# A graph-attention and expert block on one core: normed rows turned in duplicate, projections in two row halves

## The diff under test

The first norm writes its rows twice, side by side, as the second norm did already, so that turning them fills all 128 partitions: channels in partitions 0 to 63 and again in 64 to 127. `wq` lies in the lower half of `wqk` and `wk` in the upper; `wv` and `wgat` are loaded into both halves. A query product reads the lower half, its key product the upper, and they alternate; v and node products alternate between the halves, the first four tiles in one bank and the last four in another. ScalarE copies queries and keys by chunks of 512 columns, so that the first scores wait for the first chunk alone. From the second quarter on, the pair of one-hots that stood behind the first two scores on TensorE, and behind the first norm on VectorE, is placed ahead of the first norm's end on both. Both list parts of a quarter now stand behind the first norm on VectorE; one stood ahead of it.

```diff
-WEIGHTS = 27
+WEIGHTS = 29
-        wq = sb("wq", [C, P])
-        wk = sb("wk", [C, P])
-        wv = sb("wv", [C, C])
+        wqk = sb("wqk", [P, P])
+        wq, wk = wqk[0:C, :], wqk[C:P, :]
+        wv = sb("wv", [P, C])
-        wgat = sb("wgat", [C, GF])
+        wgat = sb("wgat", [P, GF])
-        trans = wide[2][0:C, :]
+        trans = wide[2][:, :]
...
@@ TensorE, quarter
                 if with_experts:
                     expert(q - 1, 2)
-                else:
-                    hist_pair(next(pairs))
+                hist_pair(next(pairs))
                 pe.wait_ge(ln_ready, 2 * q + 1)
-                transposes(cen).then_inc(ln_t_raw, 1)
+                transposes(cen2[:, :, :, :].rearrange("p t s c -> p t (s c)"), P).then_inc(ln_t_raw, 1)
...
-                for to, w, made in ((0, wq, q_raw), (2, wk, k_raw)):
-                    for c in range(2):
-                        ins = mm(bank(to + c), w[:, :], trans[:, c * BK:(c + 1) * BK], start=True, stop=True)
-                    ins.then_inc(made, 1)
-                if with_experts:
-                    pe.wait_ge(moe_ready, STEPS * q)
-                for t in range(QT):
-                    ins = mm(bank(6)[:, t * C:(t + 1) * C], trans[:, t * P:(t + 1) * P], wv[:, :], start=True, stop=True)
+                for c in range(2):
+                    for half, w in enumerate((wq, wk)):
+                        ins = mm(bank(2 * c + half), w, trans[half * C:(half + 1) * C, c * BK:(c + 1) * BK],
+                                 start=True, stop=True)
+                    ins.then_inc(qk_raw, 1)
+                for t in range(QT // 2):
+                    for half in range(2):
+                        rows_h = slice(half * C, (half + 1) * C)
+                        at = half * QT // 2 + t
+                        ins = mm(bank(4 + half)[:, t * C:(t + 1) * C], trans[rows_h, at * P:(at + 1) * P], wv[rows_h, :],
+                                 start=True, stop=True)
                 ins.then_inc(v_raw, 1)
...
-                pe.wait_ge(q_ready, q + 1)
-                pe.wait_ge(k_ready, q + 1)
+                pe.wait_ge(qk_ready, 2 * q + 1)
                 scores(0)
-                pe.wait_ge(v_ready, q + 1)
+                pe.wait_ge(qk_ready, 2 * q + 2)
                 for u in range(AU):
                     if u + 1 < AU:
                         scores(u + 1)
+                    if u == 1:
+                        pe.wait_ge(v_ready, q + 1)
+                        if with_experts:
+                            pe.wait_ge(moe_ready, STEPS * q)
                     if u >= 1:
                         attend(u - 1)
-                    if u == 0:
+                    if u == 0 and not with_experts:
                         hist_pair(next(pairs))
...
-                for t in range(QT):
-                    ins = mm(bank(1)[:, t * GF:(t + 1) * GF], ztrans[0:C, t * P:(t + 1) * P], wgat[:, :], start=True, stop=True)
+                for t in range(QT // 2):
+                    for half in range(2):
+                        rows_h = slice(half * C, (half + 1) * C)
+                        at = half * QT // 2 + t
+                        ins = mm(bank(half)[:, t * GF:(t + 1) * GF], ztrans[rows_h, at * P:(at + 1) * P], wgat[rows_h, :],
+                                 start=True, stop=True)
                 ins.then_inc(h_raw, 1)
@@ ScalarE, quarter
-                op(trans, bank(2, 2)[0:C, :], ACT.Copy).then_inc(ln_t_ready, 1)
+                op(trans, bank(2, 2), ACT.Copy).then_inc(ln_t_ready, 1)
...
-                act.wait_ge(q_raw, q + 1)
-                op(q_sb, bank(0, 2), ACT.Copy).then_inc(q_ready, 1)
-                act.wait_ge(k_raw, q + 1)
-                op(k_sb, bank(2, 2), ACT.Copy).then_inc(k_ready, 1)
+                for c in range(2):
+                    act.wait_ge(qk_raw, 2 * q + c + 1)
+                    at = slice(c * BK, (c + 1) * BK)
+                    op(q_sb[:, at], bank(2 * c), ACT.Copy)
+                    op(k_sb[:, at], bank(2 * c + 1), ACT.Copy).then_inc(qk_ready, 1)
@@ VectorE, layernorm: both norms now write the rows twice
-                if twice:
-                    shape = [P, QT, 2, C]
-                    v.tensor_tensor(cen2[:, :, :, :], ...).then_inc(ln_ready, 1)
-                else:
-                    v.tensor_tensor(cen[:, :, :], cen[:, :, :], over(lrow[:, 3, :], C), ALU.mult).then_inc(ln_ready, 1)
+                shape = [P, QT, 2, C]
+                v.tensor_tensor(cen2[:, :, :, :], ...).then_inc(ln_ready, 1)
@@ VectorE, quarter
                 v.tensor_tensor(beta[:, :, :], beta[:, :, :], over(srow[:, 2, :], POOLED), ALU.mult).then_inc(beta_ready, 1)
+                hist_pair(next(pairs))
+                dve.wait_ge(t1_ready, q + 1)
+                layernorm(link, 2 * q + 1, t1[:, :, :])
                 if first:
                     hist_pair(next(pairs))
-                if lists:
-                    lists[0][0](*lists[0][1:])
-                dve.wait_ge(t1_ready, q + 1)
-                layernorm(link, 2 * q + 1, t1[:, :, :])
-                hist_pair(next(pairs))
-                if lists:
-                    lists[1][0](*lists[1][1:])
+                for make, which in lists:
+                    make(which)
```

More of the change, by code:

```diff
@@ L246, in build @@
          s_raw, s_centred, s_exp, beta_ready, beta_t_raw, beta_t_ready, x1_raw, t1_ready,
-         var_ready, std_ready, ln_ready, ln_t_raw, ln_t_ready, q_raw, k_raw, v_raw, q_ready, k_ready, v_ready,
+         var_ready, std_ready, ln_ready, ln_t_raw, ln_t_ready, qk_raw, v_raw, qk_ready, v_ready,
          scores_raw, peak_ready, prob_ready, prob_t_raw, prob_t_act, prob_t_dve, y_raw, y_ready, rprow_ready, scale_ready,
@@ L257, in build @@
             "s_raw s_centred s_exp beta_ready beta_t_raw beta_t_ready x1_raw t1_ready "
-            "var_ready std_ready ln_ready ln_t_raw ln_t_ready q_raw k_raw v_raw q_ready k_ready v_ready "
+            "var_ready std_ready ln_ready ln_t_raw ln_t_ready qk_raw v_raw qk_ready v_ready "
             "scores_raw peak_ready prob_ready prob_t_raw prob_t_act prob_t_dve y_raw y_ready rprow_ready scale_ready "
@@ L309, in _ @@
                 (aw[0:CH, :], a["a_wT"]), (aw[CH:, :], a["a_b"]), (gamma[:, :], a["gamma"].to_broadcast([C, 1])),
-                (wv[:, :], a["wqkv"][:, 2 * C:3 * C]),
-                (wgat[:, :], a["wgat"]), (w1[:, :, :], a["w1"]), (b1[:, :], a["b1T"]),
+                (wv[0:C, :], a["wqkv"][:, 2 * C:3 * C]), (wv[C:P, :], a["wqkv"][:, 2 * C:3 * C]),
+                (wgat[0:C, :], a["wgat"]), (wgat[C:P, :], a["wgat"]), (w1[:, :, :], a["w1"]), (b1[:, :], a["b1T"]),
                 (w2[:, :, :], a["w2"].rearrange("e h c -> h e c")),
@@ L316, in _ @@
             loads += [(gatp[:, i, :], a[n].to_broadcast([P, GF])) for i, n in enumerate(("b_gat", "ln_gamma", "ln_beta"))]
-            loads += [(w[:, :].rearrange("c (h d) -> c h d", h=HEADS)[:, :, 0:HS],
+            loads += [(w.rearrange("c (h d) -> c h d", h=HEADS)[:, :, 0:HS],
                        a["wqkv"][:, i * C:(i + 1) * C].rearrange("c (h d) -> c h d", h=HEADS))
@@ L347, in _ @@
             g = nc.gpsimd
-            g.memset(wq[:, :], 0.0)
-            g.memset(wk[:, :], 0.0)
+            g.memset(wqk[:, :], 0.0)
             g.memset(wp[:, :], 0.0)
@@ L750, in quarter @@
                 act.wait_ge(ln_t_raw, 2 * q + 1)
-                op(trans, bank(2, 2)[0:C, :], ACT.Copy).then_inc(ln_t_ready, 1)
+                op(trans, bank(2, 2), ACT.Copy).then_inc(ln_t_ready, 1)
                 if with_experts:
                     moe_copy(q - 1, 3)
-                act.wait_ge(q_raw, q + 1)
-                op(q_sb, bank(0, 2), ACT.Copy).then_inc(q_ready, 1)
-                act.wait_ge(k_raw, q + 1)
-                op(k_sb, bank(2, 2), ACT.Copy).then_inc(k_ready, 1)
+                for c in range(2):
[3 more added lines that the diff above has]
+                    op(k_sb[:, at], bank(2 * c + 1), ACT.Copy).then_inc(qk_ready, 1)
                 act.wait_ge(v_raw, q + 1)
-                op(v_sb[:, :, :, 0:HS], bank(6).rearrange("p (t h d) -> p t h d", h=HEADS, d=HS), ACT.Copy)\
+                op(v_sb[:, :, :, :].rearrange("p (b t) h d -> p b (t h) d", b=2)[:, :, :, 0:HS],
+                   bank(4, 2).rearrange("p (b k) -> p b k", b=2)[:, :, 0:QT // 2 * C].rearrange("p b (t d) -> p b t d", d=HS),
+                   ACT.Copy)\
                     .then_inc(v_ready, 1)
@@ L1001, in hist_pair, with layernorm @@
                     ins.then_inc(onehot_ready, 1)
-            def layernorm(link, number, x, twice=False):
+            def layernorm(link, number, x):
                 link(v.tensor_reduce(lrow[:, 0, :], x, AX.X, ALU.add))
@@ L1010, in layernorm @@
                 link(v.reciprocal(lrow[:, 3, :], lrow[:, 2, :]))
-                if twice:
-                    shape = [P, QT, 2, C]
-                    v.tensor_tensor(cen2[:, :, :, :], cen[:, :, :].unsqueeze(2).to_broadcast(shape),
```

(19 more changed lines are left out.)

## What the kernel has to compute

```python
x = conv_attention(x)                     # 1x1 convs f, g, h; softmax(g f) h; 1x1 conv; gamma * o + x
t = to_tokens(x)                          # (16, 256, 64)
# layer 2: causal self attention, 4 heads of 16
z = ln(t)                                 # (t - mean) / sqrt(var + 1e-5), without gain
q, k, v = split(z @ W_attn)
t = t + softmax(causal(q k^T / 4)) v @ W_proj
# layer 3: graph attention gives the gates of 4 experts
z = ln(t)
h = z @ W_gat                             # (4096, 4 heads * 4)
a_src, a_dst = (h * att_src).sum(-1), (h * att_dst).sum(-1)
e = leaky_relu(a_src[src] + a_dst[dst])   # 262144 edges and 4096 loops
agg = segment_sum(h[src] * segment_softmax(e, dst), dst)
gates = softmax(top2(mean_over_heads(ln(agg + b_gat))))
t = t + sum_e gates[e] * (gelu(z @ W1[e] + b1[e]) @ W2[e] + b2[e])
```

## Where the time went without the edit

| | before |
|---|---|
| time, median of 3 | 724.39 us (718.2 to 724.43) |
| profiled execution, its own time | 722.22 us |
| span of the profile | 720.5 us |
| TensorE matmul busy | 557.3 us, 77% |
| TensorE weight load busy | 402.5 us, 56% |
| VectorE busy | 525.9 us, 73% |
| ScalarE busy | 225.9 us, 31% |
| GpSimd busy | 194.2 us, 27% |
| chain that ended last | PE 36%, DVE 33%, issue 16%, ACT 7%, POOL 5% |
| mean granted TensorE clock | 0.806 of full speed |

### Its profile

How to read it: one execution, slowest core, us unless ns; L and a number is a source line. 1 busy time by engine, 2 the same in 40 slices (tenths; PEclk the granted TensorE clock), 3 DMA queues, 4 the chain that set the end, 5 groups by cost and what they waited for, 6 DMA issues and landing times.

```text
span 720.5 us, 9213 instructions
## 1 busy us (share of the span) xinstructions
PE 557.3 (77%) x3262; PEld 402.5 (56%) x3262; DVE 525.9 (73%) x922; ACT 225.9 (31%) x502; POOL 194.2 (27%) x218
## 2 busy tenths in 40 slices
PE   0569768698976989769797675777878798889767
PEld 0356547564656546456364664666656677767443
DVE  5672999678457684486854778999999488988744
ACT  0123335163560645615465120101110111111453
POOL 4200000000000000000000057777777777775000
PEclk9995886575795777966899566889988679999969
DMA  4000000000000000000000011111111111111002
GB/s 153 0 15 0 2 1 1 5 6 11 1 1 4 1 15 0 0 0 5 0 0 0 0 11 8 9 9 8 8 8 9 8 9 8 8 8 7 1 0 59
DMA packets 15961, 7.21 MB, mean 10 GB/s; under 512 B 10434, under 2 KB 15682, under 8 KB 15682
## 3 DMA queue, kind: packets, MB, share of 16 engines
q0 software_dynamic: 6144, 1.98, 4.4%
q1 hardware_dynamic: 9794, 4.93, 2.6%
HBM read 5.52 MB, written 1.38 MB: 10 GB/s over the span
## 4 chain that ended last, share of the span: by engine, by line
PE 36%; DVE 33%; issue 16%; ACT 7%; POOL 5%; DMA 1%; DVEq 1%; POOLq 0%; ACTq 0%
DVE onehot L997 6%; PE psum L418 4%; PE psum L511 4%; POOL rows L401 3%; ACT area L777 3%; PE psum L546 3%; PE psum L425 2%; PE psum L638 2%; PE psum L449 2%; DVE larger L1241 2%; PE psum L584 2%; DVE top L1226 2%; DVE dvals L1163 2%; PE psum L516 2%; PE psum L466 2%
## 5 line engine op out<-in xcount | busy, mean ns | idle before, releaser
L401 POOL DMA_INDIRECT rows<-gat_rows,index x192 | 181.8, 947 | 61.5 <-issue 59.7
L638 PE MATMUL psum<-area,wide 128*128 128x320 f32 x384 | 120.9, 473 | 0.0
L638 PEld LDWEIGHTS psum<-area,wide 128*128 128x128 f32 x384 | 79.8, 214 | 32.3 <-issue 9.2
L803 ACT ACTIVATE oh_pt<-psum 128x1024 f32<-128x1024 f32 x28 | 28.6, 1023 | 216.4 <-PE psum L611 216.4
L387 POOL PARTITION_ALL_REDUCE abound<-amax x1 | 0.4, 370 | 292.6 <-DVE amax L1127 292.6
L611 PE MATMUL psum<-ident,wide 128*128 128x128 f32 x224 | 39.7, 335 | 43.9 <-DVE wide L1150 43.9
L1234 DVE TENSOR_TENSOR area<-oh_t,psum 128x2560 f32<-128x2560 f32 x24 | 67.7, 2821 | 4.3 <-DVE psum L1229 4.3
L418 PEld LDWEIGHTS psum<-onehot 128*128 128x128 bf16 x640 | 58.6, 135 | 11.6 <-issue 7.0
L418 PE MATMUL psum<-onehot 128*128 128x128 bf16 x640 | 62.4, 284 | 3.3 <-DVE onehot L997 3.3
L777 ACT ACTIVATE area<-psum,npeak 128x256 f32<-128x256 f32 (+1 forms) x128 | 52.0, 420 | 39.2 <-DVE npeak L1079 39.2
L618 PEld LDWEIGHTS psum<-dst_vals,oh_pt 128*128 128x128 f32 x416 | 55.1, 208 | 9.4 <-ACT oh_pt L803 5.9
(11 more groups left out here) (230 smaller groups left out, 940.3 us busy)
## 6 DMA issues: line engine op xcount, KB each, us to landing
rows<-gat_rows,index POOLq DMA_INDIRECT x192, 2.4
raw<-in_edge_index SPq DMA_DIRECT2D x2, 1024.0 KB, 6.1
wide<-in_x SPq DMA_DIRECT2D x4, 256.0 KB, 3.5
out<-area SPq DMA_DIRECT2D x8, 128.0 KB, 2.4
gat_rows<-node SPq DMA_DIRECT2D x4, 80.0 KB, 3.1
w<-in_w SPq DMA_DIRECT2D x2, 128.0 KB
wp<-in_wp SPq DMA_DIRECT2D x4, 4.0 KB
conv_w<-in_h_wT SPq DMA_DIRECT2D x1, 8.0 KB
```

Of the source, the lines that this page charges most:

```text
L401: g.indirect_dma_start(out=rows[s][:, j, 0:ROW], out_offset=None, in_=table, in_offset=bass.IndirectOffsetOnAxis(ap=index[s][:, j:j + 1], ...
L638: ins = mm(bank(4 + b)[:, 0:SUMS], oh_p[s][:, j, :], spread[s % 2][:, j, :, :].rearrange("p t v -> p (t v)"), start=False, stop=False, ski ...
```

## Forecast, written ahead of the run

A chain passing between TensorE and VectorE was taken to set the end, with VectorE's lists binding afterwards. Savings of 2.5, nearly 4, 2.4 and about nothing by quarter, plus 2, made about -11 us: 713.5 us, range 705 to 722.

## Measured

New time over old: 0.9897, so faster.

The changed kernel takes 713.37 us (median of 14 executions, 710.33 to 715.29). The kernel before, timed again beside it, takes 720.88 us (14 executions). The ratio is 0.9897, 95% interval 0.9872 to 0.9922: about 1% faster. Where one execution of a kernel is over 1.5% above its fastest, the ratio leaves it out.

A forecast was written before the change was run, and what follows sets the result against it.

The forecast's parts named there:

- first quarter, without node products: First quarter, which has no lists behind the norm: 2.5 us saved.
- head of the quarter to the first turn, 2nd / 3rd / 4th: Probabilities first turned earlier: nearly 4 us in the second quarter, 2.4 in the third, about nothing in the fourth.
- node and v products, all quarters: TensorE's products of 16 and 64 columns, alternating between row halves: 2 us saved in the sum.
- Query and key products side by side: TensorE's eight 512-column passes, 7.12 us before: about 2.2 us at full clock, 4 at half, 3 to 5 less per quarter.
- Weight loads probably bound: Node passes at 0.22 us each seem weight-load bound; half the possible saving at most, 0 to 1.8 us per quarter.
- VectorE binds in the second to fourth quarter: Behind the norm, lists of 9.2 and about 5.8 us, then about 3 us, set the first turn; TensorE ready well before.
- The strongest way to the other side: Quarters two to four: lists delay peaks, 3 us per quarter beyond TensorE's saving; paired small products gain nothing: 730 us; slower: 0.06.

## Review

### Why the prediction came out right, and which of its steps missed

The forecast was 713.5 us, and 713.37 us was measured. The main cause is the row halves, in two places. With the query, key and v products back in one half, the kernel took 719.37 us, 6.0 us more (6.2 us of span) and no faster than the kernel before (ratio 1.0001, 0.9978 to 1.0024). These products shorten the chain in the first quarter, where TensorE sets the pace: with them put back the second quarter began 9.9 us later, of which 3.3 us came back in that quarter through a higher clock at its head. With the node products (16 columns) alone back in one half, it took 725.48 us, 12.1 us more (8.5 us of span). Against both stands a cost: moving the first list behind the norm. With that list alone put back ahead of the norm the kernel took 703.99 us, 9.4 us less (9.0 us of span). 12.1 and 6.0 less 9.4 are 8.7 us, beside the 7.5 us that the whole change gained. These are medians from different chips, on which the kernel before took 720.88, 718.73 and 719.25 us, so each difference is uncertain by about 2 us. The rows written twice and ScalarE's copies by chunks were in all of these kernels and were not put back alone, so their share is not shown.

That the forecast was so near is luck in two ways. It took 10.9 us off 724.39 us, the median of three executions; fourteen gave 720.88 us for the same kernel, so only 7.5 us were saved. And errors in its terms offset each other. The spans give these terms, 9.6 us in all:

| term | forecast, us saved | measured in the profiles |
|---|---|---|
| first quarter, without node products | 2.5 | 8.5 |
| head of the quarter to the first turn, 2nd / 3rd / 4th | nearly 4 / 2.4 / about 0 | 2.25 / 1.5 / -2.0 |
| node and v products, all quarters | 2 | 6.8 (node alone) |
| first turn to the end of the quarter, without node products | not foreseen | -1.1 / -3.5 / -1.0 |
| edge loop and end | not foreseen | -1.7 |

**Query and key products side by side: right.** It was said that they would take about 2.2 us at full clock. At full clock the eight passes take 1.99 us in two halves and 3.70 us in one.

**"Weight loads probably bound" the node and v products, so half of the saving at most: wrong.** The 16 node passes went from 3.59 to 1.89 us, nearly the full half, in each of four quarters, and the 16 v passes from 1.89 to 1.00 us at full clock. That 16 columns cost as much per pass as 64 was rightly read as a fixed cost per product; the mistake was to think that this cost cannot overlap. It does when the next product lies in the other 64 rows: 3.59 us in one half stand against 1.89 in two. "TensorE: Matmul & The Clock Gate" of the Trainium skill, under "Packing small matmuls", says that a weight load overlaps with running matmuls only when the row group differs; these two figures agree with it. That weight loads make up the fixed cost is not shown.

**The first quarter, 2.5 us: mis-sized.** It was 8.5 us. Query and key products gave 3.7 us, v products 2.5, the first two scores 1.9 and the first 16 passes of the histogram block 0.8, less 0.5 for the wider norm product. The last two gains have unchanged shapes: they came from the clock, granted at 0.91 in the stretch from 50 to 69 us after 0.55 before, and so did about 0.8 us of what the v products gave. With the query, key and v products back in one half, scores and passes took their old times (0.54, 0.74, 0.85 us a score and 1.83 us), so the clock rose there because of the shorter products.

**VectorE binds in the second to fourth quarter: right, and this is why the large saving on TensorE did not show.** After the change TensorE waits 11.85 us in the second quarter where it had no wait. What was mis-sized is the way from the norm to the first turn: lists of 5.8 and 9.2 us and about 3 us behind them were forecast, 18.2 us. In the third quarter it was 20.4 us from the end of the norm to the first turn. The difference is a gap of 2.67 us ahead of the larger list, in which VectorE runs nothing and for which the profile names no releaser; the smaller list with its own gap of 0.85 us took 5.3 us, inside its 5.8. The lists are loops whose count is read at run time, but that their start takes this time is not shown. In the old order the gap did not appear: the larger list began at 263.10 us, right behind the histogram pair. The norm itself ended 0.8 us sooner, counted from the head of the quarter, since a pair of 4.5 us stands ahead of it in place of the list of 5.8, less 0.5 us for the wider product. In the fourth quarter two larger lists behind the norm made the first turn 2.0 us later than before, counted from the head of the quarter, where nothing lost was forecast.

**Not foreseen: a low clock in the first units.** Behind 11.85 us without work the granted clock is 0.52 in the next 8 us, where nearly the same units ran at 0.98 before. The windows are those of the changed kernel (clock third from the end), then of the kernel before:

```profile
174.00:182.00 8.00, 7.30 (x38) 4.84 (x40) 2.40 (x8) 5.06 (x22) 0.00 (x0) 0.52 0.00 0
```

```profile
188.00:196.00 8.00, 7.09 (x62) 4.46 (x61) 4.39 (x12) 4.44 (x18) 0.00 (x0) 0.98 0.00 0
```

The turn of the second unit takes 1.47 us there instead of 0.81. From the first turn to the end of the quarter, without the node products, the three quarters give back 1.1, 3.5 and 1.0 us, more than the whole gain at the first turn. That the low clock costs this is read from the durations; that the wait causes it is not shown. Filling 8 of the 11.85 us with other products left it as it was (714.39 us), with 3.9 to 6.4 us of wait still behind the fill. The length of the wait matters little here: with the first list back ahead of the norm the wait was only 3.80, 4.02 and 1.90 us, and the clock behind it was 0.50, 0.50 and 0.57 all the same. The same page of the Trainium skill, under "What's actually happening", ties the clock to how busy the array has lately been. The stretch behind the long wait agrees; the kernel before does not, where from 169 to 187 us matmuls ran for 18.00 of 18 us at a granted clock of 0.50. The measurement decides: what sets the clock here stays open.

**The strongest way to the other side, the lists behind the norm delay the peaks: half of it came true.** It took two things together for its 730 us: 3 us lost per quarter through the lists, and no gain from the paired small products. The first came as priced: the first list behind the norm cost 9.4 us, 3.1 us in each of three quarters. The second did not: the node products in two halves gained 12.1 us. The moves without the halves took 735.85 us (1.0206 to 1.0335 of before); why that is more than the 9.4 us of the list is open.

### What to carry to other kernels

Where TensorE sets the pace, products over 64 rows are worth two row halves even at 16 or 64 columns, when neighbours in the program alternate between the halves. Before a block is moved on an in-order engine, ask what stands hidden where it is: the first list filled VectorE's wait for t1 (1.30 us in the third quarter) and started with no gap behind the histogram pair; moved behind the norm, it left that wait empty and brought 2.3 us more of gaps ahead of the peaks. That cost 9.4 us in all (713.37 against 703.99). A part of a change that costs may hide behind one that gains, so measure each alone.

### What the runs showed of the hardware that was not expected

- Two row halves side by side nearly halve the time also of products that are bound by a fixed cost: 16 passes of 16 columns 3.59 to 1.89 us at half clock, 16 of 64 columns 1.89 to 1.00 us at full clock.
- A list loop that starts right behind another list is preceded by 2.66 to 2.69 us in which VectorE runs nothing, in all three quarters of the changed kernel; behind a histogram pair of 4.5 us the same loop started with no gap.
- The clock can stay at half through steady work: in the kernel before it was 0.50 from 169 to 187 us, with matmuls running for 18.00 of 18 us.
- The clock at the head of a quarter differs between kernels that do the same there: the conv scores of the second quarter took 3.67 us in the changed kernel and 1.99 with the node products in one half, those of the third 1.92 and 3.60. So one stretch can move by 1.7 us without a change in it.
- In the wait of the second quarter, 8 us of dense products at full clock (1.00 from 164 to 172 us) did not keep the clock up across the 3.9 us without work that followed (0.52 from 176 to 183 us).
